# Router scores by products over all partitions, copies of q on two engines, and a redrawn order in a fused decoder layer

### What does this kernel compute?

```python
def reference(x, ctx, ...):
    # 1: gated recurrence over the 64 tokens of every sequence
    def step(state, t):
        inp_t, gate_t, u_t = t
        s = jnp.tanh(state @ A.T + u_t)
        s = gate_t * s + (1.0 - gate_t) * inp_t
        return (s, s)
    ...
    x = x + _L0_attn_ref(_layernorm(x), A, B, W_in, b_in, W_gate, b_gate, W_out, b_out)
    # 2: mLSTM cell: 4 heads of 32, q from x, k and v from ctx, decay from gates
    x = x + _L0_xattn_ref(_layernorm(x), ctx, ctx, ...)
    # 3: feed-forward: a shared expert and the better of two routed ones
    xf = _layernorm(x).reshape(-1, D)
    top1 = jnp.argmax(softmax(xf @ gate_w.T), axis=-1)
    masked = xf[None] * one_hot(top1).T[:, :, None]
    h = relu(einsum('end,edh->enh', masked, w1) + b1[:, None, :])
    routing_output = (einsum('enh,ehd->end', h, w2) + b2[:, None, :]).sum(axis=0)
    shared = relu(xf @ sw1 + sb1) @ sw2 + sb2
    return x + routing_output + shared
```

### What does the change do?

The difference of the router's two weight rows, which lies on all partitions, is turned once (`rd_turn`) and split into two fp32r parts. Per group, three products of these parts with the turned tokens put the score difference of each token on all partitions of `ps_mix`. Two passes of VectorE compare it with zero and mask both parts of the turned tokens. The products and sums over tokens that VectorE did, the turn of the masked copy and its split go. Of the four copies that spread q by head, two move from VectorE to ScalarE, with a semaphore each. `PLAN` has new slots throughout, and 33 fills instead of 31. The diff, cut to its core (of `PLAN` only a few rows; declarations of semaphores are left out):

```diff
@@ PLAN @@
-    "out_product": (225, 292, 426, 536, 658, 751, 841, 925),
-    "q_heads0": (286, 343, 477, 622, 725, 821, 907, 979),
-    "q_heads1": (289, 344, 504, 624, 728, 824, 910, 1016),
-    "route": (424, 515, 653, 737, 831, 943, 999, 1073),
-    "x3_out": (415, 529, 644, 747, 835, 921, 1012, 1077),
-    "e1_turn": (445, 569, 682, 768, 866, 952, 1030, 1086),
-    "e1_out": (455, 572, 684, 773, 871, 956, 1033, 1088),
-    "e0": (459, 578, 690, 779, 876, 962, 1039, 1094),
-    "e1_rest": (457, 575, 688, 777, 873, 959, 1036, 1090),
+    "out_product": (240, 302, 440, 539, 657, 751, 843, 932),
+    "q_heads0": (273, 428, 487, 587, 737, 817, 921, 1010),
+    "q_heads1": (321, 350, 513, 603, 743, 819, 883, 988),
+    "route": (452, 553, 684, 772, 867, 951, 1031, 1084),
+    "x3_out": (431, 532, 650, 747, 839, 926, 1015, 1078),
+    "e0": (478, 573, 689, 784, 874, 959, 1035, 1094),
-    "states0": (196, 254, 300, 429, 548, 661, 756, 848),
+    "states0": (210, 243, 307, 448, 563, 703, 754, 848),
+    "e1_0": (461, 564, 687, 779, 869, 953, 1033, 1088),
+    "e1_1": (474, 568, 688, 781, 871, 955, 1034, 1090),
+    "rd_turn": (202,),
+    "rd_out": (207,),
+    "rd_rest": (211,),
-    "fill": (...31 slots, 17 to 491...),
+    "fill": (...33 slots, 12 to 419...),
...
@@ -264,9 +266,8 @@
         x3 = sb("x3", [P, NTL, D])
-        route = sb("route", [P, NTL])
-        pick = sb("pick", [P, NTL])
-        x3_e1 = sb("x3_e1", [P, NTL, D])
+        route_hi = sb("route_hi", [P, P], F32R)
+        route_lo = sb("route_lo", [P, P], F32R)
 
@@ -332,9 +335,9 @@
 
-        mix_ops = ("out_product", "y_turn", "e1_turn", "q_turn", "gates", "a_cols", "x3_turn")
+        mix_ops = ("rd_turn", "out_product", "y_turn", "route", "q_turn", "gates", "a_cols", "x3_turn")
         mix_uses = [(op, g) for n in range(SLOTS) for op in ("fill",) + mix_ops for g in at(op, n)]
-        mix_reader = {"out_product": x1_ready, "y_turn": o_ready, "e1_turn": e1_lo_ready, "q_turn": q_t_ready,
+        mix_reader = {"out_product": x1_ready, "y_turn": o_ready, "route": e1_ready, "rd_turn": rd_ready, "q_turn": q_t_ready,
                       "gates": gates_ready, "a_cols": floor_ready,
@@ -563,7 +566,7 @@
 
-                    pool.wait_ge(e1_lo_ready, g + 1)
+                    pool.wait_ge(e1_ready, g + 1)
                     if g >= 1:
@@ -726,17 +729,27 @@
                     act.activation(x3_hi[:, 0, :], ps_mix[:], ACT.Copy).then_inc(x3_t_ready, 1)
-                for g in at("e1_out", n):
-                    act.wait_ge(e1_t_done, g + 1)
-                    if g >= 1:
-                        act.wait_ge(l1_done, NK * g)
-                    act.activation(x3_hi[:, 2, :], ps_mix[:], ACT.Copy).then_inc(e1_t_ready, 1)
+                for _ in at("rd_out", n):
+                    act.wait_ge(rd_turned, 1)
+                    act.activation(route_hi[:], ps_mix[:, 0:P], ACT.Copy).then_inc(rd_hi_ready, 1)
                 for g in at("q_out", n):
...
                         act.wait_ge(gates_done, g)
-                        act.wait_ge(q_heads_ready, g)
+                        act.wait_ge(q_heads_ready[0], g)
+                        act.wait_ge(q_heads_ready[1], g)
                     act.activation(q_t[:].rearrange("p b s -> p (b s)"), ps_mix[:], ACT.Copy).then_inc(q_t_ready, 1)
+                for g in at("q_heads1", n):
+
+                    act.wait_ge(q_t_ready, g + 1)
+                    if g == 0:
+                        act.wait_ge(pool_zero, 7)
+                    else:
+                        act.wait_ge(qk_done, g)
+                    for h in range(NH // 2, NH):
+                        r = slice(DH * h, DH * h + DH)
+                        last = act.activation(q_heads[r, :, h, :], q_t[r], ACT.Copy)
+                    last.then_inc(q_heads_ready[1], 1)
                 for g in at("softplus", n):
@@ -939,7 +952,7 @@
                 if k == 2 * NHC:
-                    pe.wait_ge(e1_lo_ready, g + 1)
+                    pe.wait_ge(e1_ready, g + 1)
                 if n >= 2:
@@ -1019,10 +1032,16 @@
                     transposes(ps_mix, y_t[:].rearrange("p (k m) -> p k m", k=NTL)).then_inc(y_done, 1)
-                for g in at("e1_turn", n):
-                    mix_free("e1_turn", g)
-                    pe.wait_ge(x3_e1_ready, g + 1)
-                    transposes(ps_mix, x3_e1).then_inc(e1_t_done, 1)
+                for _ in at("rd_turn", n):
+                    mix_free("rd_turn", 0)
+                    pe.wait_ge(rows_b_ready, 1)
+                    pe.transpose(ps_mix[:, 0:P], route_diff[:], ident[:]).then_inc(rd_turned, 1)
+                for g in at("route", n):
+                    mix_free("route", g)
+                    pe.wait_ge(x3_lo_ready, g + 1)
+                    pe.matmul(ps_mix[:], route_hi[:], x3_hi[:, 0, :], start=True, stop=False)
+                    pe.matmul(ps_mix[:], route_hi[:], x3_lo[:, 0, :], start=False, stop=False)
+                    pe.matmul(ps_mix[:], route_lo[:], x3_hi[:, 0, :], start=False, stop=True).then_inc(route_done, 1)
                 for g in at("q_turn", n):
@@ -1055,7 +1074,8 @@
                     b0 = first_batch(g)
-                    pe.wait_ge(q_heads_ready, g + 1)
+                    pe.wait_ge(q_heads_ready[0], g + 1)
+                    pe.wait_ge(q_heads_ready[1], g + 1)
                     if g < NBG:
@@ -1225,22 +1245,30 @@
                     dve.tensor_tensor(x3_lo[:, 0, :], ps_mix[:], x3_hi[:, 0, :].bitcast(F32), ALU.subtract).then_inc(x3_lo_ready, 1)
-                for g in at("e1_rest", n):
-                    dve.wait_ge(e1_t_ready, g + 1)
-                    dve.tensor_tensor(x3_lo[:, 2, :], ps_mix[:], x3_hi[:, 2, :].bitcast(F32), ALU.subtract).then_inc(e1_lo_ready, 1)
-                for j in range(2):
-                    for g in at(f"q_heads{j}", n):
-
-                        dve.wait_ge(q_t_ready, g + 1)
-                        if g == 0:
-                            dve.wait_ge(pool_zero, 7)
-                        else:
-                            dve.wait_ge(qk_done, g)
-                        for h in range(2 * j, 2 * j + 2):
-                            r = slice(DH * h, DH * h + DH)
-                            last = dve.tensor_copy(q_heads[r, :, h, :], q_t[r])
-                        if j == 1:
-                            last.then_inc(q_heads_ready, 1)
+                for _ in at("rd_rest", n):
+                    dve.wait_ge(rd_hi_ready, 1)
+                    dve.tensor_tensor(route_lo[:], ps_mix[:, 0:P], route_hi[:].bitcast(F32), ALU.subtract).then_inc(rd_ready, 1)
+                for k in range(2):
+                    for g in at(f"e1_{k}", n):
+
+                        dve.wait_ge(route_done, g + 1)
+                        if g >= 1:
+                            dve.wait_ge(l1_done, NK * g)
+                        part = (x3_hi, x3_lo)[k]
+                        last = dve.scalar_tensor_tensor(part[:, 2, :], ps_mix[:], 0.0, part[:, 0, :].bitcast(F32), ALU.is_gt, ALU.mult)
+                        if k == 1:
+                            last.then_inc(e1_ready, 1)
+                for g in at("q_heads0", n):
+
+                    dve.wait_ge(q_t_ready, g + 1)
+                    if g == 0:
+                        dve.wait_ge(pool_zero, 7)
+                    else:
+                        dve.wait_ge(qk_done, g)
+                    for h in range(NH // 2):
+                        r = slice(DH * h, DH * h + DH)
+                        last = dve.tensor_copy(q_heads[r, :, h, :], q_t[r])
+                    last.then_inc(q_heads_ready[0], 1)
                 for g in at("gates_out", n):
@@ -1351,21 +1379,6 @@
                         normalise(x3, x2[:, g % 3], mv_g[1], rstd_g[1], x3_ready, h)
-                for g in at("route", n):
-
-                    dve.wait_ge(x3_ready, g + 1)
-                    if g == 0:
-                        dve.wait_ge(rows_b_ready, 1)
-                    else:
-                        dve.wait_ge(e1_t_done, g)
-                    for m in range(NTL):
-                        last = dve.tensor_tensor_reduce(x3_e1[:, m, :], x3[:, m, :], route_diff[:], 1.0, 0.0, ALU.mult, ALU.add,
-                                                        route[:, m:m + 1])
-                        then(last)
-                    settle()
-                    then(dve.tensor_scalar(pick[:], route[:], 0.0, None, ALU.is_gt))
-                    settle()
-                    dve.tensor_tensor(x3_e1[:], x3[:], pick[:].unsqueeze(2).to_broadcast([P, NTL, D]), ALU.mult).then_inc(x3_e1_ready, 1)
 
...
 # ---- launch: one core; inputs and outputs as the reference has them ----
```

More of the change, by code:

```diff
@@ L31 @@
 PLAN = {
[L32 to L46, removed]
[3 rows of a table removed]
-    "base_a": (None, 68, 118, 169, 235, 323, 405, 540),
-    "residual_base": (128, 133, 329, 437, 651, 671, 763, 843),
-    "out_product": (225, 292, 426, 536, 658, 751, 841, 925),
[7 rows of a table removed]
@@ L60 @@
```

(123 more changed lines are left out.)

### What does the profiler show before the change?

One profiled execution on the slowest core, in us unless ns is written; L12 is line 12 of the kernel. 1 busy time (PEld: TensorE's weight loads), 2 busy tenths in 40 slices (PEclk: granted clock), 3 DMA queues, 4 the chain that ended last, 5 costly groups with the idle time before them and its releaser, 6 DMA issues.

```text
span 322.5 us, 6479 instructions
## 1 busy us (share of the span) xinstructions
PE 302.7 (94%) x2247; PEld 218.3 (68%) x2247; DVE 213.5 (66%) x677; ACT 161.8 (50%) x346; POOL 110.5 (34%) x137
## 2 busy tenths in 40 slices
PE   1989999999899999999999999999999999999993
PEld 1768886887788766776766576667666665666651
DVE  2255454586878879688788978888769794454001
ACT  2445554464475474466466344544644454454540
POOL 3832536508033604331653345154341312310300
PEclk9999999999799999999999999999999999999998
DMA  4733210612012004102021200040020003100002
GB/s 120 240 106 101 77 55 2 163 36 68 2 49 53 0 4 99 32 3 61 7 74 28 67 0 3 13 120 14 21 68 0 0 4 98 36 0 2 0 0 65
DMA packets 24001, 15.24 MB, mean 47 GB/s; under 512 B 2569, under 2 KB 21538, under 8 KB 23970
## 3 DMA queue, kind: packets, MB, share of 16 engines
q1 hardware_dynamic: 23394, 14.58, 17.0%
q10 hardware_dynamic: 576, 0.26, 0.3%
HBM read 12.67 MB, written 2.16 MB: 46 GB/s over the span
## 4 chain that ended last, share of the span: by engine, by line
PE 80%; DVE 8%; issue 3%; ACT 3%; POOL 1%; SPq 1%; DMA 1%; DVEq 0%; POOLq 0%; ACTq 0%
PE ps_l L959 24%; PE ps_l L948 7%; PE ps_l L950 6%; PE ps_l L949 6%; PE ps_att L1066 5%; PE ps_pre L863 4%; PE ps_mix L784 4%; PE ps_mix L975 4%; DVE q_nat L1115 3%; PE ps_att L1078 2%; PE ps_mix L1042 2%; PE ps_l L815 2%; PE ps_mix L1014 2%; PE ps_pre L854 2%; PE ps_l L828 2%
## 5 line engine op out<-in xcount | busy, mean ns | idle before, releaser
L959 PE MATMUL ps_l<-hid,w_sb 128*128 128x512 f32 x192 | 93.0, 595 | 0.0
L715 ACT ACTIVATE hid<-ps_l,bias_cols 128x512 f32<-128x512 f32 x96 | 65.3, 687 | 55.1 <-PE ps_l L950 46.9
L948 PE MATMUL ps_l<-x_hi,w_hi 128*128 128x512 f32 x96 | 53.9, 561 | 0.0
L959 PEld LDWEIGHTS ps_l<-hid,w_sb 128*128 128x128 f32 x192 | 34.5, 189 | 20.5 <-issue 14.1
L950 PE MATMUL ps_l<-x_hi,w_lo 128*128 128x512 f32 x96 | 37.8, 394 | 0.0
L949 PE MATMUL ps_l<-x_lo,w_hi 128*128 128x512 f32 x96 | 37.6, 392 | 0.0
L630 ACT ACTIVATE ps_pre<-ps_pre 128x64 f32<-128x64 f32 x62 | 13.0, 209 | 37.8 <-PE ps_pre L863 37.8
L1141 DVE SCALAR_TENSOR_TENSOR neg_tg<-neg_tg,ps_pre 128x64 f32<-128x64 f32 x62 | 13.4, 216 | 26.6 <-ACT ps_pre L630 26.3
L863 PEld LDWEIGHTS ps_pre<-neg_tg,a_neg 128*128 128x128 f32 x122 | 21.2, 193 | 10.8 <-DVE neg_tg L1141 6.2
L505 POOL TENSOR_TENSOR s_t<-c,neg_tg 128x384 f32<-128x384 f32 (+1 forms) x16 | 17.8, 1120 | 31.3 <-PE ps_mix L1014 22.5
L585 POOL TENSOR_TENSOR decay<-causal,a_cols 128x1024 f32<-128x1024 f32 x8 | 15.4, 1924 | 36.1 <-ACT a_cols L758 36.1
(11 more groups left out here) (186 smaller groups left out, 580.0 us busy)
## 6 DMA issues: line engine op xcount, KB each, us to landing
arg<-row_scratch SPq DMA_DIRECT2D x16, 256.0 KB, 4.0
ctx_nat<-in_ctx SPq DMA_DIRECT2D x8, 256.0 KB, 3.7
x_g<-in_x SPq DMA_DIRECT2D x32, 64.0 KB, 2.2
out_x<-x SPq DMA_DIRECT2D x32, 64.0 KB, 1.8
x_tb<-in_x SPq DMA_DIRECT2D x14, 128.0 KB, 2.9
w_sb<-in_L_ffn_w SPq DMA_DIRECT2D x1, 512.0 KB, 6.2
w_nat<-in_L_ffn_w SPq DMA_DIRECT2D x1, 512.0 KB, 7.4
row_scratch<-nm_rows SPq DMA_DIRECT2D x32, 2.0 KB
```

What stands on the lines that cost most here:

```text
L715: act.activation(hid[:, m % 3, :], ps_l1[k % 2][:], ACT.Relu, bias=bias_cols[:, k:k + 1]).then_inc(hid_ready, 1)
L948: pe.matmul(ps_l1[k % 2][:], w1_hi[:, e, col:col + P], x3_hi[:, e, :], start=True, stop=False)
L959: pe.matmul(ps_l2[:], w2_sb[:, k, :], hid[:, n % 3, :], start=(k == 0), stop=(k == NK - 1)).then_inc(l2_done, 1)
```

### How fast was the old version?

| quantity | value |
|---|---|
| time, median of 3 | 323.65 us (323.44 to 326.69) |
| profiled execution, own time | 324.29 us |
| its span in the profile | 322.5 us |
| TensorE busy | 302.7 us (94%) |
| VectorE busy | 213.5 us (66%) |
| ScalarE busy | 161.8 us (50%) |
| GpSimd busy | 110.5 us (34%) |
| mean granted clock of TensorE | 0.991 |

### What was predicted before the run?

TensorE was taken to bound the kernel: at most +3.4 us of its time (+2.2 us if the fills are free) against 2 to 4 us back nearly cancel, -0.5 us, giving 323.0 us, range 318.5 to 327.0.

### Faster or slower?

The edit cost 3.3% of the run time.

The changed kernel took 334.73 us (median; 334.69 to 334.8), the kernel before 323.94 us in the same comparison: a ratio of 1.0332, 95% interval 1.0302 to 1.0363. It is slower by 10.8 us, outside the forecast range.

What follows compares the result with a forecast made beforehand.

Steps and rivals of the forecast that it cites:

- TensorE as the bound late in the kernel: From 200 to 240 us, where the router's work lies, TensorE was taken as busy 40.00 of 40.00 us.
- The products of the router: On TensorE per group, three fp32r products replace four fp32 turns: 0.70 us instead of 0.44, 2.1 us more in all.
- Two fills more: Two added fills on TensorE at 0.6 us each: 1.2 us more, unless they fall into gaps.
- A much lighter VectorE: On VectorE about 35 us of work go and 11 us come; claimed to pay only in gaps.
- Moving half of the copies of q: Lightens VectorE and shortens the first group's way to the experts; no separate size given.
- I expect 2 to 4 us back from the early gaps: TensorE's early gaps and a shallower clock dip were to return 2 to 4 us, the order there being redrawn.
- the two gaps named: TensorE's early idle time: 1.3 us between 16 and 40 us, 1.6 us between 80 and 120 us.
- the 2.6 us in which the turns of q waited for VectorE: A TensorE wait of 2.6 us, given as an example of gaps where a lighter VectorE pays.
- A shallower dip of the clock: Granted clock averaging 0.96 from 80 to 120 us was to dip less; counted within the 2 to 4 us back.
- The strongest way to the other side: Recurrence latency sets the gaps before the first expert product, so nothing comes back: 327.0 us; no chance of its own given.
- its 3.4 us: Most that TensorE's time was to grow, from longer router products, two fills and turning the router's row once.

### Why was the prediction wrong?

The main cause of the 10.8 us is the redrawn order of issue, not the router's new arithmetic: the new operations in the old order took 327.5 us (ratio 1.0110), so the order costs 7.2 us and the operations 3.3 us (the kernel before took 324.2 us beside that one and 323.9 us beside the changed kernel).

- **TensorE as the bound late in the kernel: right.** From 200 to 240 us it was busy 40.00 of 40 us before and 39.53 us after, and behind the fourth group little was lost: the turn of x3 came 10.0 us later there, 11.3 us at the last group, and the span ended 10.3 us later.
- **The products of the router, 0.26 us more per group, 2.1 us: right.** By the starts of the chain's rows, three products took 0.70 to 0.75 us. On top came 1.1 us that the sum had left out: with the new operations in the old order the turns of q waited 3.7 us for VectorE, and 2.6 us with only the copies of q moved. The router alone costs 3.6 us.
- **Two fills more, 1.2 us at most: not tested alone.** Their rows grew by 0.7 us of TensorE's busy time (18.4 to 19.1 us).
- **A much lighter VectorE, by 35 - 11 = 24 us: right in the old order, not in the new.** With the new operations in the old order its busy time fell from 213.5 to 192.3 us, by 21.2 us. In the new order it was 204.1 us, because its operations took longer.
- **Moving half of the copies of q, counted as a small gain: no effect in the old order.** Alone it took 323.9 us (ratio 0.9996). In the new order the two copies on ScalarE (1.27 us) are among the work ahead of one late activation of the experts.
- **"I expect 2 to 4 us back from the early gaps ... since the order there is redrawn": this step failed, in sign.** It took a lighter VectorE and a new order as a promise of fewer gaps, and no working stood behind its size: the two gaps named were 1.3 and 1.6 us. The one from 16 to 40 us shrank to 0.7 us, the one from 80 to 120 us grew to 4.1 us, the 2.6 us in which the turns of q waited for VectorE stayed 2.5 us, and TensorE's idle time grew by 7.4 us in all. A new order had been read as neutral or better without looking at which engines it sets against each other.
- **A shallower dip of the clock, in the same step: nothing to gain from the order.** From 80 to 120 us the granted clock was 0.96 before and 1.00 after, but it was also 1.00 with the new operations in the old order. Two executions of the kernel before at mean clocks of 0.991 and 1.000 took 324.58 and 324.59 us.
- **The strongest way to the other side, 327.0 us, in which nothing comes back,** is close to what the operations alone gave (327.5 us), but partly by luck: its 3.4 us count 1.2 us of fills that that kernel does not have, and leave out the 1.1 us of longer waits. It was the upper end of the range, and nothing in the forecast allowed for an order that loses time.

What the order lost, as far as it was shown:

1. GpSimd's additions of the bias b_out and of the mask now start as VectorE normalises. On the way to x3, the third sublayer's input, single tiles of 0.34 us took 1.33, 1.99 and 1.99 us in the first three groups, and TensorE stood 1.08, 0.86 and 0.88 us. Four waits on GpSimd brought 334.7 down to 332.6 us.
2. ScalarE got the inverse deviation of the second sublayer's output (`h_rstd`) ahead of activations of the experts and of a copy that the recurrence needs, once with the softplus of the gates and three table loads of 1.28 us each. TensorE stood 1.79, 1.14 and 1.27 us. Redrawing five slots of ScalarE, with three table loads fewer, gave 332.4 us. Taking away the three loads but leaving the activations behind gave 336.5 us, 335.0 us in the execution with nearly the full clock, so it is not the number of loads that counted but what stood behind them.
3. Both together gave 329.4 us. The last 1.8 us to the old order stay open.

### What carries over to other kernels?

A change that comes with a new order of issue is two changes; run the operations in the old order first, and judge the order by itself. Here the operations cost 3.3 us and the order 7.2 us. For the order, do not look at busy shares but at the few instructions that the limiting engine will wait for, and ask what the engines beside them start in that moment. Where two engines block each other, a wait on the one that has time can be faster than none, as the four waits on GpSimd were here by 2.1 us.

### What did the runs show of the hardware?

- A normalisation of VectorE (one tile, 128x128, fp32, SBUF to SBUF) that took 0.34 us took 1.33 us when it started with a GpSimd addition of 1.26 us, and 1.99 us with one of 1.91 us: it ended 0.08 us behind the other. Operations with two SBUF inputs were also longer beside GpSimd: one of 0.69 us took 1.42 us in the changed kernel, and `decay` of 1.22 us took 2.19 us with the four waits added.
- A load of ScalarE's tables took 1.28 us in every case, and an activation that waited for nothing else started 0.01 to 0.02 us behind it. The Trainium skill, "ScalarE: Activation LUTs", section "What ACT_TABLE_LOAD costs", gives about 1283 ns for the load, which agrees, and about 1380 ns of drain on top. These traces do not show the drain: from the end of the activation before to the start of the next one it is 1.3 us.
- TensorE's granted clock was at the lower level for 3.4 us between 20 and 320 us in two of the traces: in the changed kernel with three table loads fewer, after a wait of 2.22 us, and in the kernel before, after one of 0.92 us. After 1.79 us in the changed kernel, and after the same 0.9 us in both kernels in the old order, it stayed at the higher level. So the length of the last wait alone does not settle it.
